# One short chunk per expert ahead of the expert loop, and the last stage's normalisation with tokens on partitions

## The edit

Every expert gets one short chunk of fixed size (9, 4, 4 and 9 slots) that runs ahead of the loop and takes the expert's first slots; the loop's chunks take what is left of it. The table of slots, the buffers' parities and the counts of the semaphores follow. The table's last numbers are made behind one more split of the shared expert (`splits(12, 0)`). In the last stage `centre` swaps its operands, so that tokens come out on partitions, in four products of 128 columns a part; `variance` goes away, and ScalarE's square sums along its row into `sums2` instead. The reciprocal roots of the first four steps move from VectorE to GpSimd, in the midst of its column copies; the router and the first two products of the indexed tokens' experts move from step 5 to step 6; the order at the end is another, with the experts' second product in two parts.

```diff
--- before.py
+++ after.py
@@ -49,9 +49,11 @@
 RC = SLOTS * SEG
 KEPT = (3, 2, 2, 3)
 KEPT0 = (0, 0, 1, 0)
-NR = (2 * 3 * NB + E * (SLOTS - 1)) // SLOTS
-NRMIN = -(-2 * 2 * NB // SLOTS)
-NSLOT = NR * SLOTS
+LEAD = (9, 4, 4, 9)
+NR = (2 * 3 * NB + E * (SLOTS - 1) - sum(LEAD) - 2 * (LEAD[1] // 2 + 1)) // SLOTS
+NRMIN = -(-(2 * 2 * NB + 2 * LEAD[0] // 3 - sum(LEAD)) // SLOTS)
+LEAD_AT = tuple(NR * SLOTS + sum(LEAD[:e]) for e in range(E))
+NSLOT = -(-(NR * SLOTS + sum(LEAD)) // 4) * 4
 ROW = SLOTS + 1
 NCNT = -(-3 * NB // SLOTS)
 FAR = 16384
...
@@ -506,9 +513,10 @@
 
             def square(k):
                 act.wait_ge(c_done, k + 1)
-                if k >= 2:
-                    act.wait_ge(var_mm, k - 1)
-                nc.scalar.activation(sq[:, k % 2, :], psy[0], ACT.Square).then_inc(sq_ready, 1)
+                for n in range(MG):
+                    i = nc.scalar.activation(sq[:, k % 2, n * P:(n + 1) * P], psy[k % 2][:, n * P:(n + 1) * P],
+                                             ACT.Square, accum_out=sums2[:, k * MG + n:k * MG + n + 1])
+                i.then_inc(sq_ready, 1)
 
             def g_high(k):
                 act.wait_ge(g_made, k + 1)
...
@@ -542,8 +550,10 @@
                 nc.scalar.activation(sqg[:, cols], centre_bank(n), ACT.Square).then_inc(gsq_ready, 1)
 
             def root(q):
-                act.wait_ge(var_taken, q + 3)
-                nc.scalar.activation(tms, tms, ACT.Sqrt).then_inc(root_made, 1)
+                act.wait_ge(sq_ready, 2 * q + 6)
+                two = slice((2 * q + 4) * MG, (2 * q + 6) * MG)
+                nc.scalar.activation(roots2[:, two], sums2[:, two], ACT.Sqrt, bias=epss,
+                                     scale=WS * WS / FH).then_inc(root_made, 1)
 
             def groot(g):
                 act.wait_ge(gvar_taken, g + 1)
...
@@ -556,21 +566,21 @@
                 silu(k)
                 if k + 2 < NQ:
                     c_high(k + 2)
+                if k == 6:
+                    gsilu(0, 0)
                 if k >= 1:
                     square(k - 1)
                 g_high(k)
-                if k == 5:
-                    gsilu(0, 0)
+                if k == 6:
                     gsilu(0, 1)
-                if k == 6:
+                    score(0)
                     gsilu(0, 2)
                     gsilu(0, 3)
-                    score(0)
                 if k == 7:
                     mix(0)
                     gsilu(0, 4)
+            root(0)
             square(NQ - 1)
-            root(0)
             gcentre(0, 0)
             gcentre(0, 1)
             root(1)
...
@@ -608,22 +618,15 @@
 
             def centre(k):
                 pe.wait_ge(g_ready, k + 1)
-                if k >= 1:
-                    pe.wait_ge(sq_ready, k)
-                else:
+                if k >= 2:
+                    pe.wait_ge(sq_ready, k - 1)
+                elif k == 0:
                     pe.wait_ge(late_done, 2)
-                for part in range(2):
-                    mm = pe.matmul(psy[0], Cm, ghl[:, k % GR, part, :], start=(part == 0), stop=(part == 1))
+                for n in range(MG):
+                    for part in range(2):
+                        mm = pe.matmul(psy[k % 2][:, n * P:(n + 1) * P], ghl[:, k % GR, part, n * P:(n + 1) * P], Cm,
+                                       start=(part == 0), stop=(part == 1))
                 mm.then_inc(c_done, 1)
-
-            def variance(k):
-                pe.wait_ge(sq_ready, k + 1)
-                if k >= 2:
-                    pe.wait_ge(var_taken, k // 2)
-                for n in range(MG):
-                    mm = pe.matmul(psy[1][:, k * MG + n:k * MG + n + 1], sq[:, k % 2, n * P:(n + 1) * P],
-                                   onesm[:, 0:1], start=True, stop=True)
-                mm.then_inc(var_mm, 1)
 
             def second(k):
                 if k >= 6:
...
@@ -693,36 +700,33 @@
             output_late(1)
             for k in range(1, NQ):
                 first(k)
-                centre(k - 1)
-                if k >= 2:
-                    variance(k - 2)
-                if k >= 4:
-                    second(k - 4)
-                if k == 5:
+                if k == 6:
                     pe.wait_ge(fwr_in, 16)
                     router(0)
                     gfirst(0, 0)
                     gfirst(0, 1)
+                centre(k - 1)
+                if k >= 4:
+                    second(k - 4)
                 if k == 6:
                     gfirst(0, 2)
                     gfirst(0, 3)
                 if k == 7:
                     gfirst(0, 4)
+                    turn_hot(0)
             centre(NQ - 1)
-            variance(NQ - 2)
+            second(5)
             second(4)
-            variance(NQ - 1)
-            second(5)
             for n in range(3):
                 gcentre(0, n)
-            second(6)
-            second(7)
-            turn_hot(0)
-            gvariance(0)
             pe.wait_ge(w3s_in, 16)
             pe.wait_ge(ce8_in, 16)
             pick(0)
-            gsecond(0)
+            second(6)
+            gvariance(0)
+            gsecond(0, 0, 4)
+            second(7)
+            gsecond(0, 4, NJ)
 
             def group(g):
                 pe.wait_ge(moe_ready, g)
...
@@ -767,28 +763,16 @@
                 nc.vector.scalar_tensor_tensor(ghl[:, k % GR, 1, :], g32[:, k % 2, :], 1.0 / WS, ghl[:, k % GR, 0, :],
                                                ALU.mult, ALU.subtract).then_inc(g_ready, 1)
 
-            def roots(q):
-                dve.wait_ge(var_mm, 2 * q + 2)
-                two = slice(2 * q * MG, (2 * q + 2) * MG)
-                nc.vector.tensor_scalar(tms, psy[1][:, two], 1.0 / FH, EPS, ALU.mult, ALU.add).then_inc(var_taken, 1)
-                dve.wait_ge(var_taken, q + 1)
-                inverse_root(link, rstd[:, two], tms, qms)
-                link(nc.vector.tensor_scalar(rstd[:, two], rstd[:, two], 1.0 / WS, None, ALU.mult))
-
-            def late_roots_in(q):
-                dve.wait_ge(var_mm, 2 * q + 2)
-                two = slice(2 * q * MG, (2 * q + 2) * MG)
-                nc.vector.tensor_scalar(tms, psy[1][:, two], WS * WS / FH, EPS * WS * WS, ALU.mult,
-                                        ALU.add).then_inc(var_taken, 1)
-
             def late_roots(q):
                 two = slice(2 * q * MG, (2 * q + 2) * MG)
                 dve.wait_ge(root_made, q - 1)
-                link(nc.vector.reciprocal(rstd[:, two], tms))
+                link(nc.vector.reciprocal(rstd[:, two], roots2[:, two]))
 
             def rows(k):
                 dve.wait_ge(x_rows_in[k], 16)
-                dve.wait_ge(u_done, k + 1)
+                dve.wait_ge(u_done, 6 if k == 4 else k + 1)
+                if k < 4:
+                    dve.wait_ge(var_taken, k // 2 + 1)
                 for n in range(MG):
                     row = xw[:, n, k * D:(k + 1) * D]
                     i = nc.vector.scalar_tensor_tensor(row, row_bank(k, n), rstd[:, k * MG + n:k * MG + n + 1], row,
...
@@ -863,22 +847,30 @@
                 glink(nc.vector.tensor_tensor(rse, rse, rstdg[:, 1:NJ], ALU.mult))
                 glink(nc.vector.tensor_tensor(rstdg[:, 0:1], rstdg[:, 0:1], rm[:, 3:4], ALU.mult))
 
-            def mixed(g):
-                dve.wait_ge(gu_done, g * 5 + 1)
-                nc.vector.scalar_tensor_tensor(moe, last_bank(0), rstdg[:, 0:1], moe, ALU.mult,
-                                               ALU.add).then_inc(moe_step[0], 1)
+            def picked(g):
                 dve.wait_ge(pick_mm, g + 1)
                 nc.vector.tensor_scalar(moe2, psy[1][:, D:2 * D], rm[:, 4:5], None, ALU.mult).then_inc(moe_step[1], 1)
-                for j in range(1, NJ):
+
+            def mixed(g, lo=0, hi=NJ):
+                if lo == 0:
+                    dve.wait_ge(gu_done, g * 5 + 1)
+                    nc.vector.scalar_tensor_tensor(moe, last_bank(0), rstdg[:, 0:1], moe, ALU.mult,
+                                                   ALU.add).then_inc(moe_step[0], 1)
+                for j in range(max(lo, 1), hi):
+                    if j == NJ - 1:
+                        dve.wait_ge(moe_step[1], g * 5 + 5)
+                        nc.vector.tensor_tensor(moe2, moe2, moe, ALU.add).then_inc(moe_step[0], 1)
                     if j % 2 == 0:
                         dve.wait_ge(gu_done, g * 5 + (j // 2 + 1))
+                    if j == NJ - 1:
+                        dve.wait_ge(moe_step[0], g * 5 + 5)
+                        nc.vector.scalar_tensor_tensor(moe, last_bank(j), rse[:, j - 1:j], moe2, ALU.mult,
+                                                       ALU.add).then_inc(moe_ready, 1)
+                        continue
                     dve.wait_ge(moe_step[j % 2], g * 5 + (j + 1) // 2)
                     part = (moe, moe2)[j % 2]
                     nc.vector.scalar_tensor_tensor(part, last_bank(j), rse[:, j - 1:j], part, ALU.mult,
```

(255 more changed lines are left out.)

24 lines of the change are left out of this document (14 added, 10 removed).

## The computation

```python
w_be = jnp.sum(topk_w[..., None] * onehot, axis=1)      # two of four experts per batch
mask[1, L_head:L_head + L_wrist] = 0.0                   # expert 1 and 2 skip a third
mask[2, :L_head] = 0.0
for e in range(E):
    h = jax.nn.gelu(context_c @ ew1[e] + eb1[e], approximate=True)      # 256 -> 1024
    y = h @ ew2[e] + eb2[e]                                             # 1024 -> 256
    out = out + w_be[:, e][:, None, None] * mask[e][None, :, None] * y
out = out + jax.nn.gelu(context_c @ sw1 + sb1, approximate=True) @ sw2 + sb2
...
sh = _ln(jax.nn.silu(x1) * x2, s_ln_g, s_ln_b)           # x1, x2: 256 -> 128, every token
shared_out = jnp.einsum('bth,dh->btd', sh, sw3) + sb3    # 128 -> 256
...
z = _ln(jax.nn.silu(h1) * h2, sel_ln_g, sel_ln_b)        # eight experts, 512 tokens
out_all = jnp.einsum('meh,edh->med', z, ew3) + eb3
final_out = shared_out.at[index_b, index_t].set(shared_moe_out + expert_moe_out)
x = x + final_out
```

## Baseline

| what | value |
|---|---|
| time, median of 3 | 575.2 us (574.32 to 575.45) |
| profiled execution, its own time | 575.54 us |
| its span in the trace | 573.8 us |
| TensorE matmul busy | 563.2 us (98%) |
| VectorE, ScalarE, GpSimd busy | 407.7, 262.8, 181.2 us |
| granted TensorE clock, mean | 0.996 |
| chain that ended last | TensorE 91%, VectorE 5% |

### Profiler output for the unedited kernel

The page is one execution under the profiler, slowest core; times in us unless marked ns, Lnnn a source line. Parts: engine busy times, 40 slices in busy tenths (PEclk is TensorE's granted clock), DMA queues, the critical chain, the costliest instruction groups (busy, mean ns, idle before and its releaser), DMA issues.

```text
span 573.8 us, 16960 instructions
## 1 busy us (share of the span) xinstructions
PE 563.2 (98%) x5098; PEld 501.7 (87%) x5099; DVE 407.7 (71%) x1083; ACT 262.8 (46%) x576; POOL 181.2 (32%) x537
## 2 busy tenths in 40 slices
PE   8999999999899999999999999999999999999995
PEld 5888888886789999999999999999999998866784
DVE  5969987775945678686767688776655655768675
ACT  6666757723234343443434344343534344546360
POOL 0260000000782535344343514425252410387000
PEclk9999999999999999999999999999999999999998
DMA  8722245101000223321000000000000000291232
GB/s 267 245 97 73 75 151 176 57 2 38 1 2 3 97 89 112 111 112 39 1 3 2 3 1 4 1 2 5 3 1 3 3 4 4 87 365 65 77 110 81
DMA packets 28478, 36.90 MB, mean 64 GB/s; under 512 B 4762, under 2 KB 24115, under 8 KB 28132
## 3 DMA queue, kind: packets, MB, share of 16 engines
q1 hardware_dynamic: 28292, 35.57, 18.4%
q0 software_dynamic: 96, 0.20, 0.1%
HBM read 27.30 MB, written 8.53 MB: 62 GB/s over the span
## 4 chain that ended last, share of the span: by engine, by line
PE 91%; DVE 5%; issue 1%; ACT 1%; DMA 1%; SPq 0%; DVEq 0%; POOL 0%; ACTq 0%; POOLq 0%
PE ps_out L1204 41%; PE ps_hidden L1174 40%; PE ps_hidden L604 3%; PE ps_hidden L653 1%; PE ps_out L624 1%; DVE hbuf L1394 1%; DVE hbuf L1392 1%; DMA W<-in_sw 1%; PE ps_hidden L688 1%; PE ps_out L1253 1%; PE ps_turn L637 1%; PE ps_out L616 1%; PE ps_small L637 1%; DVE X L794 1%; DVE ytmp L1555 0%
## 5 line engine op out<-in xcount | busy, mean ns | idle before, releaser
L1204 PE MATMUL ps_out<-hbuf,W 128*128 128x242 f16 (+2 forms) x2304 | 250.9, 269 | 1.9 <-DVE hbuf L1394 1.9
L1204 PEld LDWEIGHTS ps_out<-hbuf,W 128*128 (+1 forms) x2304 | 225.1, 98 | 20.0 <-issue 2.2
L1044 ACT ACTIVATE h<-ps_hidden,b 128x242 f32<-128x242 f32 (+1 forms) x384 | 155.4, 466 | 70.9 <-PE ps_hidden L1174 64.5
L1802 POOL COPY xs<-X 128x88 f16 x352 | 127.9, 412 | 175.9 <-PE ps_hidden L1174 173.7
L1174 PE MATMUL ps_hidden<-xs,W 128*128 128x242 f16 x1536 | 164.0, 267 | 0.0
L1174 PEld LDWEIGHTS ps_hidden<-xs,W 128*128 x1536 | 150.1, 98 | 8.9 <-issue 0.5
L1394 DVE TENSOR_TENSOR hbuf<-h,hbuf 128x484 f16<-128x484 f32 (+2 forms) x192 | 129.8, 676 | 7.5
L1678 DVE SCALAR_TENSOR_TENSOR acc<-ytmp,wrow,acc 128x44 f32 (+1 forms) x352 | 65.6, 260 | 88.6 <-ACT ytmp L1135 82.9
L1392 DVE CAST hbuf<-h 128x484 f16<-128x484 f32 (+2 forms) x192 | 84.6, 440 | 14.4 <-ACT h L1044 13.6
L1174 PE MATMUL ps_hidden<-X,W 128*128 128x256 f16 (+1 forms) x768 | 87.3, 273 | 1.2 <-DVE W L1377 1.0
L1135 ACT ACTIVATE ytmp<-ps_out,b 128x242 f32<-128x242 f32 (+1 forms) x64 | 26.1, 460 | 133.6 <-PE ps_out L1204 133.6
(11 more groups left out here) (305 smaller groups left out, 314.1 us busy)
## 6 DMA issues: line engine op xcount, KB each, us to landing
stage<-in_ew SPq DMA_DIRECT2D x16, 512.0 KB, 3.9
stage<-in_xR SPq DMA_DIRECT2D x8, 512.0 KB, 3.8
moved_rows<-stage SPq DMA_DIRECT2D x8, 512.0 KB, 2.6
X<-moved_rows SPq DMA_DIRECT2D x8, 512.0 KB, 9.9
out_rows<-X SPq DMA_DIRECT2D x16, 256.0 KB, 2.2
W<-in_xT SPq DMA_DIRECT2D x7, 512.0 KB, 9.3
W<-in_fw SPq DMA_DIRECT2D x1, 2304.0 KB, 11.9
W<-in_sw SPq DMA_DIRECT2D x4, 256.0 KB, 4.2
```

The costliest lines, as they stand in the source:

```text
L1044: i = nc.scalar.activation(h32[:, j, k * size:(k + 1) * size], ps1[j][:, k * size:(k + 1) * size], ACT.Gelu_apprx_tanh, bias=b1[:, bass.ds ...
L1204: mm = pe.matmul(out, w2(e, wp, hb, db), h, start=(n == 0), stop=(n == 3 * HB - 1))
L1802: i = nc.gpsimd.tensor_copy(xs[:, parity, :, j * SEG:(j + 1) * SEG], X[:, :, bass.ds(cols[j], SEG)])
```

## A guess before measuring

TensorE, busy for 98% of the span, was taken to set the time. Leads 3.3 us, variance products 4.3 us and the end's fill 3 us off 575.2 gave 564.6 us; predicted 565 us, range 553 to 577.

## Measured

Faster: a run takes 3.6% less time than it did.

The changed kernel takes 554.15 us (median of 4 runs, 554.09 to 556.62) against 575.25 us before: 21.1 us less, ratio 0.9642 with a 95% interval of 0.9614 to 0.9669. Its profiled execution has a span of 552.1 us against 573.8 us.

| stretch of the profiled execution | before | after | difference |
|---|---|---|---|
| start to the first expert chunk's hidden layer | 161.0 us | 159.6 us | -1.4 |
| from there to the last slot added | 335.7 us | 320.0 us | -15.7 |
| from there to the end | 77.1 us | 72.5 us | -4.6 |

What follows compares the result with a forecast made beforehand.

Steps and rivals of the forecast that it cites:

- How many chunks drop: Expert loop: three dropped full chunks likeliest, returning 32.1 us against 28.8 us for the leads, a gain of about 3.3 us.
- The price of a chunk: Expert loop: a full chunk of 11 slots takes 5.45 + 5.26 = 10.71 us, 0.97 us a slot.
- The price of a short chunk: Lead chunks: 4 slots estimated at 5.6 us, between 3.9 and 9.4; 9 slots 8.8 us; all four about 28.8 us.
- The variance products: Last stage, TensorE: eight products of 0.79 us go, 6.3 us; ScalarE's longer squares take back some 2 us, leaving 4.3.
- GpSimd off the path: Last stage: GpSimd's roots, and the router a step later, should just stay off the path; no time counted.
- The fill at the end: Before the end TensorE stands from about 555.6 to 562.1 us; splitting expert outputs around the last row products fills about 3 us.
- The last stage's sum: Last stage: 4.3 us from the variance products and 3 us from the filled wait, 7.3 us won.

Runs made afterwards that it cites:

- run 18: Not a follow-up run: here "run" is a verb, TensorE had executed 18 products of one column each (2.1 us).

## Looking back

### Why the prediction had the direction right and half the size

The change made the kernel 21.1 us faster (575.25 to 554.15 us). The forecast was 10.6 us. The cause of the measured gain is that **all four experts dropped a full chunk from the loop**: 32 chunks became 28, at 9.92 us each, against 24.0 us for the four short chunks put in front. That is 15.7 us, and the loop's stretch in the trace fell by 15.7 us. The leads alone, without the last stage's change, gained 16.5 us; the last stage's change alone 3.7 us. The forecast had 3.3 us for the leads: of the missing 12.4 us the fourth dropped chunk is 9.9 us, and the prices of the chunks are 2.5 us. For the last stage it had 7.3 us, which was too much. That the second miss took back part of the first was luck.

- **How many chunks drop: the step that failed first.** The forecast took three of four as likeliest, since no row showed the gate's choice. Worked out from the reference's gate on these inputs, the experts get 10, 51, 6 and 61 batches, which is 30, 102, 12 and 183 slots; over full chunks of 11 they leave 8, 3, 1 and 7, and the leads of 9, 4, 4 and 9 cover every one. With a lead of 2 for the expert that leaves 3, the loop had 29 chunks and the kernel took 563.68 us: two slots decide about a whole chunk. At the measured prices three drops are worth 5.8 us in all (3 x 9.92 - 24.0), and the fourth 9.9 us more.
- **The price of a chunk.** The forecast had 10.71 us, from two products of 5.45 and 5.26 us late in the chain. The 5.45 us row was a shared chunk of 256 columns, not an expert's of 242, and the 5.26 us row was the output of the last expert chunk, behind the loop. Inside the loop an expert's product takes 4.96 us early and late (up to 5.15 us in a few places), so a chunk costs 9.92 us.
- **The price of a short chunk.** The forecast had 5.6 us for 4 slots, between 3.9 by columns and 9.4 by the 98 ns of a weight load. The chain shows 1.88 us a product, 3.76 us in all: close to the 3.9 us by columns, with no floor at the weight load. The 98 ns of the weight-load rows is the recorded length of one load; the loads overlap, 48 of them in 2.01 us, and run beside the products, 48 of 88 columns in 1.88 us, which is 39 ns each. Four leads cost 24.0 us where the forecast had 28.8.
- **The variance products** of the last stage, 8 x 0.79 = 6.3 us, did go, and ScalarE did not take it back in the early steps: the forecast took 2 us off for its longer squares, but four squares of 128 columns, each with a read of its sum, took 1.1 us (496.21 to 497.35 in the first step), not 1.5, and steps 1 to 3 went by every 3.1 us, where before a step with its variance took 3.8.
- **GpSimd off the path: wrong.** The roots on GpSimd and the later router were to stay off the path. TensorE waits 1.45 us for row products that wait for the roots, and 1.0 us for the gather behind them. With the roots moved back to VectorE the gather's wait went and TensorE reached the experts' variance 1.2 us sooner by the trace, but the median did not measurably change (554.42 against 554.15 us). Executions at the same mean granted clock differ by 1.6 to 2.3 us in favour of the roots on VectorE, one or two of each. So the roots on GpSimd gained nothing, and what they cost, between nothing and some 2 us, stays open.
- **The fill at the end: wrong.** TensorE was to have stood from 555.6 to 562.1 us, with 3 us to be filled. The chain of waits had left TensorE there, but TensorE was busy with row products and the experts' variance and stood 0.72 us. The chain names what released each step, not which engines are idle. The reordering could win no more than that, and with VectorE's row products now among its last work the end after TensorE got 0.5 us longer (6.1 us against 5.7 us with the leads alone; both kept the full clock there).
- **The last stage's sum**: the variance products gone, two new waits, the old wait at the end gone, a longer end: -6.3 + 2.5 - 0.7 + 0.5 = -4.0 us. The run with it alone measured -3.7 us; the forecast was -7.3. Between the two profiled executions the last stage differs by 4.6 us, which holds more than that: in the profiled execution before, the granted clock stood at half (1.2 GHz) from 563 to 566 us, and eight products of the experts took 3.61 us there and 1.83 us after. The run with the old last stage and the leads kept the full clock at the same place and its last stage took 75.8 us instead of 77.1. So some 1.3 us of the 4.6 is the clock in that one execution, and not the change; 3.3 us are left, and the 0.7 us between that and the sum lie in small differences that no term names.

### What to carry to other kernels

When work comes in whole chunks, the gain of a better packing is a count: find the remainders that the data leave, because one slot can be worth a chunk of 9.92 us and no profile row shows how full the last chunk was. Price a chunk from a row whose shape and line are certainly its own, here 242 columns and not 256. Before giving an engine's gap to a reordering, look at that engine's own order of instructions: the chain of waits may leave an engine that is hardly ever idle.

### What the runs showed of the hardware

A product with 128 rows of weights and fp16 operands took, start to start, 39 ns for 88 columns (1.88 us / 48), 85 ns for 198 (4.08 / 48), 103 ns for 242 (4.96 / 48) and 109 ns for 256 (5.24 / 48), with a weight load before each; but 25 ns for 44 columns (1.20 / 48), where the line through the others would give 21. The Trainium skill, "TensorE: Matmul & The Clock Gate", section "Wait — 56ns, not 53.3ns?", gives the columns at 2.4 GHz plus about 2.5 ns and a floor of about 25 ns however few columns there are. These five sizes agree with both; an estimate from that page for a lead of 4 slots, 96 x (88 / 2.4 + 2.5) ns = 3.76 us, is what the trace shows.

GpSimd's small operations, 0.20 us alone, stretched to 0.60 and 1.2 us where VectorE worked on two operands in SBUF, and ended within 0.1 us of VectorE's. The Trainium skill, "GPSIMD Engine Reference", section "1. Specifications", says that the two engines share SBUF interfaces and contend when VectorE has two SBUF inputs; the trace after agrees, with 7.0 us for the first set of roots, and 4.2 us for the second set, from 516.30 us, at 0.20 us for each operation (0.23 us the last), while VectorE was idle or read PSUM.

The granted clock fell to half near the end in two of the six profiled executions of this study (the kernel before, about 562.7 to 566.1 us, and the one with the roots on VectorE, about 540.4 to 543.8 us). Before, TensorE had stood 0.72 us just ahead of it; the run with the leads alone stood 0.7 us at the same place and kept the full clock; and with the roots on VectorE TensorE had no such wait. In both, TensorE had shortly before run 18 products of one column each (2.1 us), but so had the others, which kept the clock. What sets it off stays open; it cost TensorE 1.7 to 1.8 us where it happened, as much as a small change gains.
